# A larger source of zeros, and expert weights that are loaded in three portions beside the scatter

## The chip, the cores and the metric

The kernel runs on one core of a Trainium2 chip. The metric is the device time of one execution in microseconds (us). TensorE (PE), VectorE (DVE), ScalarE (ACT) and GpSimd (POOL) have their own instruction streams; SyncE (SP) computes nothing here and issues plain transfers on one DMA queue (q1), while POOL issues the indirect transfers (scatter with an index per row) on another (q0). Both queues are served by the same 16 DMA engines of the core. Semaphores order the streams; a DMA adds 16 to its semaphore when it has landed.

## The reference

One macaron block on x of 1024 tokens by 256 features, in float32:

```
x = x + 0.5 * ffn(layernorm(x))
x = x + attn(layernorm(x))      # gated linear attention, 2 heads of 128, chunks of 64
x = x + 0.5 * ffn(layernorm(x)) # the same weights again

def ffn(x):
    shared = (silu_and_mul(x @ shared_gate_up_w.T) @ shared_down_w.T) * sigmoid(x @ sgate_w.T)
    topk_w, topk_ids = top_k(softmax(x @ gate_w.T), 4)      # 16 experts
    for e in range(16):
        h = silu_and_mul(x @ w13[e].T)                      # 176 hidden features
        sparse += (h @ w2[e].T) * (weight of e for this token, or 0)
    return shared + sparse
```

## The kernel before, in words

Tokens are sorted to experts through DRAM. A table `slots` of 47 tiles (`TL`) of 128 rows has, for each expert, as many whole tiles as its tokens need; a row (`ROW` = 276 words, 1104 bytes) is a normalized token, its 16 expert weights and its number. The table must be zero where no token is put, so SP first fills it with zeros from an SBUF tile (L256). POOL then scatters the tokens: 32 indirect stores (`dispatch`, L735), one for each of 8 token tiles and 4 choices, each of 128 rows (141,312 bytes), once the fill has landed (`s_fill`) and DVE has worked out the places (`s_pos`, L887). When all 32 have landed (`s_disp`), SP reads the slots back tile by tile (L283), and PE runs the expert products on each: a transpose (L368), the first product (L382), a second transpose (L389), the second product (L400). DVE copies a result to one of four tiles `ys` (L926) and POOL adds it with an indirect accumulating store into one of two DRAM tables `sums`, which SP zeroed before (L263). At the end the sums are read back and added to x.

While the slots are filled and the tokens scattered, PE runs the shared expert in 12 units (L335 and L340 in, L357 out): ten of them ahead of the slots, the last two behind. Units 0 and 1 use the first part of the shared weights; unit 2 waits for the rest (`s_ws2`, L257 and L258). The first product of the first slot waits for all expert weights: four loads of W13 (L260, 4 experts each, 1.44 MB) and one of W2 (L261, 3.15 MB), which count on `s_we` to 80.

SP's stream sets the order of the plain transfers: inputs, first shared weights, the fill, the other shared weights, W13, W2, the two `sums` tables, then the reads of slots. Nothing of this depends on the scatter except the reads. All this is done in the first ffn (f = 0); the second (f = 1), behind the attention, has its weights in SBUF and its tables of zeros written already, and its scatter waits for landing behind the 12th and the 24th store.

Of the kernel before, what the change touches and what calls it, by code (L numbers as in the profile page):

```python
# [13 lines left out]
P = 128  # L14
N = 1024
D = 256
KD = D // P
NT = N // P
HALF = 512
NE, TOPK = 16, 4  # L20
# [10 lines left out]
TL = (TOPK * N + NE * (P - 1)) // P  # L31
SLOTS = TL * P

R_CF, R_ID, ROW = D, D + NE, D + NE + 4

NA = 2
NX, NY = 3, 4

NJ = 6
LAST = FS - (NJ - 1) * P  # L40
# [12 lines left out]
def spread(a, axis, n):  # L53

    a = a.unsqueeze(axis)
    shape = list(a.shape)
    shape[axis] = n
    return a.broadcast_to(shape)


def macaron(nc, x, w13, w2, wsh1, wsh2, wgate, wkqv, woT, normw, consts, iconsts, out):
# [8 lines left out]
    with ctx:  # L70
        ps = ctx.enter_context(nc.psum_tensor("ps", [P, 8, HALF], F32))
        slots_dram = nc.dram_tensor("slots", [SLOTS, ROW], F32, kind="Internal").ap()
        sums_dram = [[nc.dram_tensor(f"sums{f}_{a}", [N + P, D], F32, kind="Internal").ap() for a in range(NA)]
                     for f in range(2)]
# [18 lines left out]
        zeros = sb("zeros", [P, ROW])  # L93
# [37 lines left out]
        def area(at, n):  # L131
            return ar[:, at:at + n]
# [8 lines left out]
        xs_all = sb("xs", [P, NX * ROW])  # L141
        xs = [xs_all[:, i * ROW:(i + 1) * ROW] for i in range(NX)]
        ys = [area(3776 + i * D, D) for i in range(NY)]

        back = sb("back", [P, NT, D])
        acb = [back[:, i * 2 * NA:(i + 1) * 2 * NA, :].rearrange("p (a t) n -> p a t n", a=NA) for i in range(2)]
# [35 lines left out]
        s_cst, s_ics, s_wg, s_ws, s_ws2, s_we, s_wa, s_fill, s_zero, s_zero2, s_out = (  # L182
            sem(n) for n in "s_cst s_ics s_wg s_ws s_ws2 s_we s_wa s_fill s_zero s_zero2 s_out".split())
# [55 lines left out]
        @block.sync  # L239
        def _(sp):  # L240
            def load_x(q):
                sp.dma_start(X[:, 2 * q:2 * q + 2, :], x[:, 2 * q:2 * q + 2, :]).then_inc(s_x[q], 16)

            load_x(0)
            load_x(1)
            sp.dma_start(cst[:, :], consts).then_inc(s_cst, 16)
            sp.dma_start(WG[:, :, :], wgate).then_inc(s_wg, 16)
            load_x(2)
            load_x(3)
            sp.dma_start(ics[:, :], iconsts).then_inc(s_ics, 16)  # L250

            sp.dma_start(WS1[:, :, 0:4, :], wsh1[:, :, 0:4, :]).then_inc(s_ws, 16)
            sp.dma_start(WS2[:, 0:2, :], wsh2[:, 0:2, :]).then_inc(s_ws, 16)
            sp.wait_ge(s_set, 1)

            sp.dma_start(slots_dram.rearrange("(t p) n -> p t n", p=P), spread(zeros[:, :], 1, TL)).then_inc(s_fill, 16)  # L256
            sp.dma_start(WS1[:, :, 4:, :], wsh1[:, :, 4:, :]).then_inc(s_ws2, 16)  # L257
            sp.dma_start(WS2[:, 2:, :], wsh2[:, 2:, :]).then_inc(s_ws2, 16)  # L258
            for e in range(0, NE, 4):
                sp.dma_start(W13[:, e:e + 4, :, :], w13[e:e + 4].rearrange("e k p n -> p e k n")).then_inc(s_we, 16)  # L260
            sp.dma_start(W2[:, :, :, :], w2.rearrange("e c p n -> p e c n")).then_inc(s_we, 16)  # L261
            for a in range(NA):
                sp.dma_start(sums_dram[0][a][:, :].rearrange("(t p) n -> p t n", p=P),  # L263
                             spread(zeros[:, 0:D], 1, NT + 1)).then_inc(s_zero, 16)

            def meanwhile(i):

                if i < KD:
                    sp.dma_start(WA[:, i, :], wkqv[:, i, :]).then_inc(s_wa, 16)
                elif i == KD:  # L270
                    sp.dma_start(WO[:, :, :], woT).then_inc(s_wa, 16)
                elif i == KD + 1:
                    sp.dma_start(nw[:, :], normw).then_inc(s_wa, 16)
                elif i < KD + 2 + NA * (NT + 1):
                    a, t = divmod(i - KD - 2, NT + 1)
                    sp.dma_start(sums_dram[1][a][tok(t), :], zeros[:, 0:D]).then_inc(s_zero2, 16)

            for f in range(2):
                sp.wait_ge(s_disp, 16 * NT * TOPK * (f + 1))
                for i in range(TL):  # L280

                    wait(sp, s_hm, TL * f + i - NX + 1)
                    sp.dma_start(xs[i % NX], slots_dram[tok(i), :]).then_inc(s_xs[i % NX], 16)  # L283
                    if f == 0 and i >= NX:
                        meanwhile(i - NX)
                for a in range(NA):
                    sp.wait_ge(s_sum[a], 16 * turns_of(a) * (f + 1))
                for q in range(NT // 2):
                    wait(sp, s_xu, NT * 2 * f + 2 * q - 2 if q >= 2 else 0)
                    for a in range(NA):  # L290
                        rows = sums_dram[f][a][2 * q * P:(2 * q + 2) * P, :].rearrange("(t p) n -> p t n", p=P)
                        sp.dma_start(acb[q % 2][:, a, :, :], rows).then_inc(s_acb[q % 2], 16)
            for t in range(NT):
                sp.wait_ge(s_xu, 2 * NT + t + 1)
                sp.dma_start(out[tok(t), :], X[:, t, :]).then_inc(s_out, 16)
            sp.wait_ge(s_out, 16 * NT)
# [430 lines left out]
        @block.gpsimd  # L727
        def _(pool):
            def dispatch(f):
                pool.wait_ge(s_ids, 1)  # L730
                pool.wait_ge(s_fill, 16)
                pool.wait_ge(s_pos, f + 1)
                for t in range(NT):
                    for r in range(TOPK):
                        pool.indirect_dma_start(  # L735
                            out=slots_dram[:, :], out_offset=bass.IndirectOffsetOnAxis(ap=pos[:, t, r:r + 1], axis=0),
                            in_=XR[:, t, :], in_offset=None).then_inc(s_disp, 16)
                    if f == 1 and t in (2, 5):

                        pool.wait_ge(s_disp, 16 * TOPK * (NT * f + t + 1))  # L740

            def gather_sums(f):
                pool.wait_ge((s_zero, s_zero2)[f], 16 * NA * (1, NT + 1)[f])
                for i in range(TL):
                    a = i % NA
                    pool.wait_ge(s_y, TL * f + i + 1)

                    wait(pool, s_sum[a], 16 * (turns_of(a) * f + i // NA))
                    pool.indirect_dma_start(  # L749
                        out=sums_dram[f][a][:, :], out_offset=bass.IndirectOffsetOnAxis(ap=idx[:, i:i + 1], axis=0),  # L750
                        in_=ys[i % NY], in_offset=None, compute_op=ALU.add).then_inc(s_sum[a], 16)

            pool.memset(steps[:, :], 1.0).then_inc(a_steps, 1)
            pool.wait_ge(a_steps, 1)
            pool.memset(steps[:, :].rearrange("p (c n) -> p c n", n=CH)[:, :, 0], 0.0).then_inc(a_steps, 1)
            def attention():
                def grown(t):
                    pool.wait_ge(a_e, t // 2 + 1)
                    pool.wait_ge(a_K, t // 4 + 1)
                    wait(pool, a_sc, t - 1)  # L760
                    pool.tensor_tensor(Kg[t % 2][:, :, :], K[:, :, tok(t)], A[:, :, tok(t)], ALU.mult).then_inc(a_kg, 1)

                def decayed(t):
                    pool.wait_ge(a_q, 2 * (t // 4) + 2)
                    wait(pool, a_o, t - 3)
                    pool.tensor_tensor(Qd[t % 4][:, :, :], Q[:, :, tok(t)], E1[:, :, tok(t)], ALU.mult).then_inc(a_qk, 1)

                def squares(t):
                    pool.wait_ge(a_ow, t + 1)
                    wait(pool, f_y, t - 1)  # L770
                    pool.tensor_tensor(Os[t % 2], OT[t % 4][:, :, :], OT[t % 4][:, :, :], ALU.mult).then_inc(f_sq, 1)

                for i in range(NT + 3):
                    if i < NT:
                        grown(i)
                        decayed(i)
                    if i >= 3:
                        squares(i - 3)

            dispatch(0)  # L780
            gather_sums(0)
            attention()
            dispatch(1)
            gather_sums(1)

        @block.vector
        def _(dve):
# [114 lines left out]
            def slots(f):  # L902
# [17 lines left out]

                def result(i):
                    dve.wait_ge(s_l2, TL * f + i + 1)
                    if i >= NY:
                        a = (i - NY) % NA
                        dve.wait_ge(s_sum[a], 16 * (turns_of(a) * f + (i - NY) // NA + 1))
                    dve.tensor_copy(ys[i % NY], ps[:, 2 + i % 2, 0:D]).then_inc(s_y, 1)  # L926

                dve.wait_ge(s_tab, f + 1)
                e = expert(0)
# [36 lines left out]
            def attention():  # L966
# [57 lines left out]
                for i in range(NT + 4):  # L1024
# [12 lines left out]
                    if i >= 4:  # L1037
                        scale(2, i - 4)

            dve.memset(zeros[:, :], 0.0)  # L1040
            dve.memset(warm[:, :], 0.0)
            dve.memset(ones[:, :], 1.0)
# [71 lines left out]
```

## Time and profile before

| what | value |
|---|---|
| three runs | 491.25, 497.65, 501.38 us (median 497.65) |
| profiled execution | 490.67 us |
| its span, first to last instruction | 488.6 us (2.1 us lie around it) |
| PE busy | 446.6 us (91%), mean granted clock 0.962 |
| POOL, DVE, ACT busy | 226.3, 240.3, 120.9 us |
| DMA | 65.44 MB, mean 134 GB/s |

The page of the profile cuts the span into 40 slices of 12.2 us. PE is at nine tenths or more in most of them; the first three have 5, 9 and 7 tenths. The DMA engines are at 7 to 9 tenths in the first six slices, with 258 to 387 GB/s, and fall to about half of that rate when the slots are being worked on. A share above 1.00 in the rows below means that transfers of one engine overlap.

### The profile page before, as it was taken

Reading aid. Unit: us, or ns where it says so; the run is one execution under the profiler, and the core shown is the slowest. Engines: PE = TensorE matmul, PEld = TensorE weight load, DVE = VectorE, ACT = ScalarE, POOL = GpSimd, SP = SyncE. Lnnn points to the kernel's source line nnn. Section 1 sums busy time; section 2 is a strip of 40 time slices with the busy share of each in tenths; the row PEclk is TensorE's granted clock in tenths of the full one; section 3 lists DMA queues with packets and bytes.
Section 4 is the critical chain, followed back from the end, with each engine's and each line's share of the span. In section 5 each row is a group of like instructions: output and inputs, shape, how many; then the busy total and the mean of one; then the engine's idle time right before and its main releaser. Section 6 shows DMA issues by size and latency. Waiting matters only on the chain.

```text
span 488.6 us, 7127 instructions
## 1 busy us (share of the span) xinstructions
PE 446.6 (91%) x1949; PEld 306.0 (63%) x1949; DVE 240.3 (49%) x708; ACT 120.9 (25%) x352; POOL 226.3 (46%) x188
## 2 busy tenths in 40 slices
PE   5979997999999999888969889999799999999980
PEld 3635554677777777544649855655477777777750
DVE  5581122455555555376696568122155555555526
ACT  3300101222222222026637531110122222222200
POOL 0027770456566665500165105666056666656630
PEclk8599999999999999999999999999799999999996
DMA  7999994788876666450000002232256666666646
GB/s 258 340 351 387 335 350 169 182 161 162 164 136 112 114 113 101 55 172 0 1 0 2 1 1 71 97 111 93 58 91 114 103 117 108 111 113 113 88 82 220
DMA packets 56308, 65.44 MB, mean 134 GB/s; under 512 B 5456, under 2 KB 52432, under 8 KB 56272
## 3 DMA queue, kind: packets, MB, share of 16 engines
q1 hardware_dynamic: 39664, 43.62, 30.2%
q0 software_dynamic: 16608, 21.37, 25.7%
q8 instruction: 18, 0.29, 0.2%
q14 instruction: 18, 0.15, 0.1%
HBM read 31.20 MB, written 33.77 MB: 133 GB/s over the span
## 4 chain that ended last, share of the span: by engine, by line
PE 65%; DMA 16%; DVE 8%; SPq 5%; issue 4%; ACT 2%; POOLq 0%; DVEq 0%
PE ps L382 18%; PE ps L400 13%; DMA sums<-ar,idx 11%; PE ps L357 7%; PE ps L335 6%; PE ps L340 5%; SPq L257 4%; PE ps L368 3%; PE ps L389 3%; PE ps L455 3%; DMA WS<-wsh 2%; DMA back<-sums 2%; PE ps L536 1%; DVE ar L983 1%; DVE X L946 1%
## 5 line engine op out<-in xcount | busy, mean ns | idle before, releaser
L749 POOL DMA_INDIRECT sums<-ar,idx x94 | 145.4, 1547 | 117.3 <-DVE ar L926 47.3
L382 PE MATMUL ps<-W,ar 128*128 x376 | 129.5, 467 | 2.8 <-ACT ar L617 2.7
L400 PE MATMUL ps<-W,ar 88*128 x376 | 97.1, 380 | 3.3 <-DVE ar L919 3.3
L735 POOL DMA_INDIRECT slots<-XR,pos x64 | 62.9, 983 | 73.0 <-DMA slots<-zeros 31.2
L913 DVE SCALAR_TENSOR_TENSOR ar<-ps,xs,ar 128x176 f32<-128x176 f32 x94 | 37.7, 401 | 100.7 <-ACT ar L622 100.7
L382 PEld LDWEIGHTS ps<-W,ar 128*128 128x128 f32 x376 | 64.7, 192 | 25.0 <-issue 5.5
L622 ACT ACTIVATE ar<-ps 128x176 f32<-128x176 f32 x94 | 29.8, 318 | 178.2 <-PE ps L382 178.2
L400 PEld LDWEIGHTS ps<-W,ar 88*128 88x128 f32 x376 | 64.0, 190 | 9.8 <-issue 4.6
L926 DVE COPY ar<-ps 128x256 f32<-128x256 f32 x94 | 39.9, 424 | 25.8 <-PE ps L400 17.5
L335 PE MATMUL ps<-XT,WS 128*128 128x512 f32 x96 | 49.2, 637 | 2.9 <-DMA WS<-wsh 2.9
L357 PE MATMUL ps<-WS,ar 128*128 128x256 f32 (+1 forms) x192 | 45.4, 381 | 0.5 <-DVE ar L827 0.5
L357 PEld LDWEIGHTS ps<-WS,ar 128*128 128x128 f32 (+1 forms) x192 | 35.9, 189 | 15.8 <-issue 11.3
L368 PEld LDWEIGHTS ps<-cst,xs 128*128 128x128 f32 x188 | 26.5, 143 | 29.8 <-issue 19.6
L827 DVE TENSOR_TENSOR ar<-ps,ar 128x512 f32<-128x512 f32 x20 | 13.8, 690 | 56.1 <-PE ps L340 52.0
L611 ACT ACTIVATE ar<-ps 128x512 f32<-128x512 f32 (+1 forms) x24 | 14.3, 596 | 106.8 <-PE ps L335 106.8
L368 PE MATMUL ps<-cst,xs 128*128 128x128 f32 x188 | 36.4, 276 | 4.2 <-issue 4.2
L617 ACT ACTIVATE ar<-ps 128x256 f32<-128x256 f32 x94 | 36.1, 384 | 16.1 <-PE ps L368 15.9
L340 PE MATMUL ps<-XT,WS 128*128 128x512 f32 x80 | 38.9, 609 | 0.0
L919 DVE COPY ar<-ps 88x256 f32<-88x256 f32 x94 | 38.6, 410 | 0.1
L389 PE MATMUL ps<-cst,ar 128*88 128x128 f32 x188 | 36.3, 274 | 0.0
L335 PEld LDWEIGHTS ps<-XT,WS 128*128 128x128 f32 x96 | 18.7, 200 | 18.5 <-issue 14.2
L389 PEld LDWEIGHTS ps<-cst,ar 128*88 128x88 f32 x188 | 23.2, 124 | 11.1
(130 smaller groups left out, 389.4 us busy)
## 6 DMA issues: line engine op xcount, KB each, us to landing
xs<-slots SPq DMA_DIRECT2D x94, 138.0 KB
slots<-zeros SPq DMA_DIRECT2D x1, 6486.0 KB, 26.2
W<-w SPq DMA_DIRECT2D x4, 1408.0 KB, 19.5
back<-sums SPq DMA_DIRECT2D x16, 256.0 KB, 3.0
W<-w SPq DMA_DIRECT2D x1, 3072.0 KB, 29.6
sums<-zeros SPq DMA_DIRECT2D x2, 1152.0 KB, 22.8
sums<-zeros SPq DMA_DIRECT2D x18, 128.0 KB, 3.1
sums<-ar,idx POOLq DMA_INDIRECT x94, 4.1
```

The source lines that it names most:

```text
L335: mm = pe.matmul(ps[:, 4 + u % 2, :], WS1[:, k, 2 * j, :], XT[:, k, half(h)], start=k == 0, stop=k == KD - 1)
L340: mm = pe.matmul(ps[:, 6 + u % 2, :], WS1[:, k, 2 * j + 1, :], XT[:, k, half(h)], start=k == 0, stop=k == KD - 1)
L357: mm = pe.matmul(ps[:, 2 * h + i // 2, i % 2 * D:(i % 2 + 1) * D], Hs[u % 2][rows, tok(i)], WS2[rows, j, :], start=first and i % 2 == 0, s ...
L368: mm = pe.transpose(ps[:, i % 2, k * P:(k + 1) * P], xs[i % NX][:, k * P:(k + 1) * P], ident)
L382: mm = pe.matmul(ps[:, 4 + i % 2, 0:2 * FE], xt[i % 2][:, k * P:(k + 1) * P], w, start=k == 0, stop=k == KD - 1)
L389: mm = pe.transpose(ps[0:KE, 6 + i % 2, c * P:(c + 1) * P], hm[i % 2][:, c * KE:(c + 1) * KE], ident)
L400: mm = pe.matmul(ps[:, 2 + i % 2, 0:D], ht[i % 2][:, c * P:(c + 1) * P], w, start=c == 0, stop=c == 1)
L735: pool.indirect_dma_start(out=slots_dram[:, :], out_offset=bass.IndirectOffsetOnAxis(ap=pos[:, t, r:r + 1], axis=0), in_=XR[:, t, :], in_o ...
L749: pool.indirect_dma_start(out=sums_dram[f][a][:, :], out_offset=bass.IndirectOffsetOnAxis(ap=idx[:, i:i + 1], axis=0), in_=ys[i % NY], in_ ...
L913: dve.scalar_tensor_tensor(hm[i % 2], ps[:, 4 + i % 2, FE:2 * FE], row[:, bass.ds(e + R_CF, 1)], sg[i % 2], ALU.mult, ALU.mult).then_inc(s ...
L919: dve.tensor_copy(ht[i % 2], ps[0:KE, 6 + i % 2, 0:D]).then_inc(s_htc, 1)
L926: dve.tensor_copy(ys[i % NY], ps[:, 2 + i % 2, 0:D]).then_inc(s_y, 1)
```

## The change

The zeros of the fill now come from `blank`, 4 rows long (1104 words for each partition), which DVE clears first of all; it lies over the area of the `ys` tiles, so the first result of f = 0 waits until both `sums` tables are zero. The fill gives each partition 47 rows of the table that follow one another, so 4 rows are one piece of 4416 bytes (before: one row, 1104 bytes); the rest of 3 rows is a second DMA. The zeros of `sums` are pieces of 3072 bytes (before 1024). SP loads 8 experts' W13 at once, waits until 12 stores have landed, loads the other 8 and zeroes the first `sums`, waits for 24 stores, loads W2 and zeroes the second. POOL now waits for landing behind the 12th and 24th store in f = 0 too.

```
+        blank = area(3776, ZR * ROW)            # ZR = 4
 @block.sync
-            sp.dma_start(slots_dram.rearrange("(t p) n -> p t n", p=P), spread(zeros[:, :], 1, TL)).then_inc(s_fill, 16)
+            fill = slots_dram.rearrange("(p t) n -> p (t n)", p=P)
+            most = TL // ZR * ZR * ROW
+            sp.dma_start(fill[:, 0:most].rearrange("p (t n) -> p t n", n=ZR * ROW), spread(blank, 1, TL // ZR)).then_inc(s_fill, 16)
+            sp.dma_start(fill[:, most:], blank[:, 0:TL % ZR * ROW]).then_inc(s_fill, 16)
             sp.dma_start(WS1[:, :, 4:, :], wsh1[:, :, 4:, :]).then_inc(s_ws2, 16)
             sp.dma_start(WS2[:, 2:, :], wsh2[:, 2:, :]).then_inc(s_ws2, 16)
-            for e in range(0, NE, 4):
+            def experts_in(e):
                 sp.dma_start(W13[:, e:e + 4, :, :], w13[e:e + 4].rearrange("e k p n -> p e k n")).then_inc(s_we, 16)
+            def no_sums(a):
+                rows = sums_dram[0][a][:, :].rearrange("(p t) n -> p (t n)", p=P).rearrange("p (t n) -> p t n", n=3 * D)
+                sp.dma_start(rows, spread(blank[:, 0:3 * D], 1, (NT + 1) // 3)).then_inc(s_zero, 16)
+            experts_in(0)
+            experts_in(4)
+            sp.wait_ge(s_disp, 16 * TOPK * 3)
+            experts_in(8)
+            experts_in(12)
+            no_sums(0)
+            sp.wait_ge(s_disp, 16 * TOPK * 6)
             sp.dma_start(W2[:, :, :, :], w2.rearrange("e c p n -> p e c n")).then_inc(s_we, 16)
-            for a in range(NA):
-                sp.dma_start(sums_dram[0][a][:, :].rearrange("(t p) n -> p t n", p=P),
-                             spread(zeros[:, 0:D], 1, NT + 1)).then_inc(s_zero, 16)
+            no_sums(1)
 @block.gpsimd, dispatch
-                pool.wait_ge(s_fill, 16)
+                pool.wait_ge(s_fill, 32)
-                    if f == 1 and t in (2, 5):
+                    if t in (2, 5):
                         pool.wait_ge(s_disp, 16 * TOPK * (NT * f + t + 1))
 @block.vector
+                    if f == 0 and i == 0:
+                        dve.wait_ge(s_zero, 16 * NA)      # ahead of the first result
+            dve.memset(blank, 0.0)
             dve.memset(zeros[:, :], 0.0)
```

SP's stream from the fill to the first reads of slots, before (a row is a DMA issue with its line, target, source and shape; `ar` is the area that holds `blank`):

```order
L256 DMA slots<-zeros 128x47x276 [waits s_set]
L257 DMA WS<-wsh 128x2x896
L258 DMA WS<-wsh 128x1024
L260 DMA W<-w 128x8x352 x4
L261 DMA W<-w 96x32x256
L263 DMA sums_0<-zeros 128x9x256
L263 DMA sums_1<-zeros 128x9x256
L283 DMA xs<-slots 128x276 [waits s_disp]
```

The same place in the changed kernel, whose lines are numbered a little higher:

```order
L261 DMA slots<-ar 128x11x1104 [waits s_set]
L262 DMA slots<-ar 128x828
L263 DMA WS<-wsh 128x2x896
L264 DMA WS<-wsh 128x1024
L266 DMA W<-w 128x8x352 x2
L266 DMA W<-w 128x8x352 [waits s_disp]
L266 DMA W<-w 128x8x352
L270 DMA sums_0<-ar 384x1x768
L280 DMA W<-w 96x32x256 [waits s_disp]
L270 DMA sums_1<-ar 384x1x768
L300 DMA xs<-slots 128x276 [waits s_disp]
```

Two waits for the scatter now stand inside the row of loads, W2 has moved behind the first `sums`, and the reads of slots stand behind W2 and the second `sums` as before.

POOL's stream at the start of the scatter in the changed kernel; before, the first row was followed by 31 stores (`x31`) without a wait:

```order
L752 DMA slots<-XR,pos 6016x276 [waits s_pos,s_fill,s_ids]
L752 DMA slots<-XR,pos 6016x276 x11
L752 DMA slots<-XR,pos 6016x276 [waits s_disp]
L752 DMA slots<-XR,pos 6016x276 x11
L752 DMA slots<-XR,pos 6016x276 [waits s_disp]
L752 DMA slots<-XR,pos 6016x276 x7
```

The 13th and the 25th store now each wait for the landing of all before them.

## Rows read from the trace of the kernel before

**Rows 1.** Page, chain that ended last: shares of the span by engine.

```profile
PE 65%; DMA 16%; DVE 8%; SPq 5%; issue 4%; ACT 2%; POOLq 0%; DVEq 0%
```

**Rows 2.** Timeline of SP: start, length, engine, line, operation, target<-source, count.

```profile
5.36 0.61 SPq L256 DMA_DIRECT2D slots<-zeros  x1
6.01 18.00 SPq L257 DMA_DIRECT2D WS<-wsh  x1
...
78.40 0.81 SPq L283 DMA_DIRECT2D xs<-slots  x2
```

**Rows 3.** One line, L256, the fill: from issue to landing.

```profile
DMA to landing us min/median/max: 26.2/26.2/26.2
```

**Rows 4.** Timeline of POOL, f = 0: first and last of 32 stores; brackets: idle before, releaser.

```profile
32.42 1.14 POOL L735 DMA_INDIRECT slots<-XR,pos  x1 [31.21 <-DMA slots<-zeros]
...
72.47 0.96 POOL L735 DMA_INDIRECT slots<-XR,pos  x1 [0.31 <-issue]
```

**Rows 5.** One line, L735, from 30 to 80 us: landing of the 32 stores.

```profile
DMA to landing us min/median/max: 5.3/6.0/7.0
```

**Rows 6.** Timeline of PE, f = 0: unit 2 behind its wait, and the last unit's like products.

```profile
35.16 3.68 PE L335 MATMUL ps<-XT,WS 128*128 128x512 f32 x4 [2.94 <-DMA WS<-wsh]
...
71.75 1.88 PE L335 MATMUL ps<-XT,WS 128*128 128x512 f32 x4
```

**Rows 7.** Stretches: busy of PE, PEld, DVE, ACT, POOL, then clock, DMA share, GB/s.

```profile
20.00:25.00 5.00, 5.00 (x7) 1.99 (x6) 4.43 (x22) 2.15 (x4) 0.00 (x0) 0.50 1.12 339
40.00:45.00 5.00, 5.00 (x17) 3.00 (x16) 0.69 (x1) 0.60 (x1) 3.78 (x5) 1.00 1.05 386
55.00:60.00 5.00, 5.00 (x16) 2.63 (x15) 1.10 (x2) 0.60 (x1) 3.78 (x5) 1.00 1.10 319
70.00:75.00 5.00, 5.00 (x17) 3.04 (x16) 0.69 (x1) 0.60 (x1) 2.82 (x3) 1.00 1.07 388
35.30:38.70 3.40, 3.40 (x5) 1.32 (x6) 1.69 (x3) 0.00 (x0) 2.79 (x3) 0.50 1.07 384
345.90:352.70 6.80, 6.11 (x14) 3.29 (x13) 1.54 (x5) 1.40 (x4) 0.00 (x0) 0.50 0.11 25
```

**Rows 8.** Timeline of PE, f = 0: end of the shared units, first and fifth slot.

```profile
75.18 3.62 PE L357 MATMUL ps<-WS,ar 128*128 128x256 f32 x16
80.69 0.41 PE L368 MATMUL ps<-cst,xs 128*128 128x128 f32 x2 [1.89 <-issue]
...
89.95 0.38 PE L368 MATMUL ps<-cst,xs 128*128 128x128 f32 x2
```

**Rows 9.** Timeline of DVE, f = 0: first clear, first statistics, places.

```profile
0.86 0.29 DVE L1040 MEMSET zeros<- 128x276 f32 x1 [0.86 <-PEq L1107]
...
4.30 0.43 DVE L803 BATCH_NORM_STATS2 st<-X 128x6 f32<-128x256 f32 x1 [1.84 <-DMA X<-x]
...
29.33 0.17 DVE L887 TENSOR_SCALAR pos<-m 128x32 int32<-128x32 f32 x1
```

**Rows 10.** Timelines, f = 1: places; stores 1, 13, 25, 32; the read of slots.

```profile
295.37 0.17 DVE L887 TENSOR_SCALAR pos<-m 128x32 int32<-128x32 f32 x1
...
296.35 1.02 POOL L735 DMA_INDIRECT slots<-XR,pos  x1 [19.82 <-DVE pos L887]
...
313.42 0.97 POOL L735 DMA_INDIRECT slots<-XR,pos  x1 [1.75 <-DMA slots<-XR,pos]
...
330.36 0.97 POOL L735 DMA_INDIRECT slots<-XR,pos  x1 [1.96 <-DMA slots<-XR,pos]
...
339.28 0.97 POOL L735 DMA_INDIRECT slots<-XR,pos  x1 [0.30 <-issue]
...
341.78 1.28 SPq L283 DMA_DIRECT2D xs<-slots  x3
```

**Rows 11.** Timeline of PE, f = 1: first and fifth slot.

```profile
343.98 0.41 PE L368 MATMUL ps<-cst,xs 128*128 128x128 f32 x2 [2.32 <-issue]
...
355.89 0.38 PE L368 MATMUL ps<-cst,xs 128*128 128x128 f32 x2
```

More of the change, by code:

```diff
@@ L37 @@
 NX, NY = 3, 4
+ZR = 4
 NJ = 6
```

## The prediction

> **What bounds the kernel now.** The chain of waits puts 65% of the span on PE and 16% on DMA [rows 1]. So I looked for what stands ahead of PE's work in the stage that the change touches, the first 81 us, and read SP's, POOL's and PE's timelines there. Two things end late. The fill is issued at 5.36 and lands 26.2 later, at 31.57 [rows 2, 3]; POOL begins to scatter at 32.42, and behind the fill in the same queue the second part of the shared weights comes so late that PE stands still for 2.94 us before unit 2 at 35.16 [rows 4, 6]. Then the 32nd store begins at 72.47, SP can read slots at 78.40, and PE turns the first slot at 80.69, 1.89 us after its shared units have ended [rows 2, 4, 8]. So it is the scatter with the read behind it, not PE, that sets the start of the slots, by 1.89 us. From there PE works through 47 slots without a long stop, so what this start loses or wins goes into the end.
>
> The stretches show that the DMA engines have no free time all this while: their share is 1.05 to 1.12 at 20, 40, 55 and 70 us [rows 7]. The rate is 339 GB/s in the fill, 386 with W13 and the stores, 319 with W2 and the stores, 388 with the zeros of `sums` and the stores. A store carries 0.141 MB each 1.29 us (40.05 us for 31 steps [rows 4]), 110 GB/s; so W13 itself moves at 276 GB/s and W2 at 209.
>
> **The larger clear and fill.** DVE's clear of 276 words takes 0.29 us [rows 9]; 1104 words are four times that, 1.16 us. It delays all that waits for DVE's constants to about 2.8 us, ahead of the fill's issue at 5.36 and of the first statistics at 4.30, which waits 1.84 us for x [rows 2, 9]. Cost 0; without that slack it would be 1.16.
>
> The fill is 47 x 128 x 1104 B = 6.64 MB. At 339 GB/s it takes 19.6 us. No row shows a bulk write in pieces of 4416 bytes. The bounds: 339 GB/s, the same as now (no gain), and 388, the best stretch, whose traffic is nearly all writes to DRAM [rows 7]: 17.1 us, 2.5 less. A loss I bound by 0, as the fill writes no more bytes in fewer pieces. I take 388, since that stretch too writes rows to DRAM from SBUF: the fill lands at 29.1. The Trainium skill ("DMA: Bandwidth & Descriptors", section "Where 436 GB/s comes from") puts the limit of transfers between HBM and SBUF at about 358 GB/s for a core; by it the fill would take 18.5 us and gain an estimated 1.0. The stretch at 388 is above that, so the measurement decides here, but the fill itself moves at 339 now, and I keep "hardly faster" as a rival.
>
> **What the earlier fill is worth.** In f = 1 POOL starts 0.81 us after the places are done (295.54 to 296.35 [rows 10]); in f = 0 they are done at 29.50 [rows 9], so POOL can start at 30.31 at the earliest, 2.11 sooner than now; the fill no longer decides. PE's unit 2 starts at about 32.7 in place of 35.16, and without a long stop its products need not run at the half clock (0.50 between 35.3 and 38.7, 3.68 against 1.88 us [rows 6, 7]): PE is free of the shared units at about 74.5 in place of 78.80. This alone brings nothing, as PE then waits for the slots.
>
> **The waits in the scatter.** f = 1 has them, without other traffic: the 13th store begins 17.07 us after the first, the 25th 34.01, the 32nd 42.93, and SP's read 45.43 [rows 10]. In f = 0 now, without waits but with landings of 6.0 us under load [rows 5], the read came 45.98 after the first store. So two waits cost about as much as a loaded last landing. Applied from 30.31: 13th store 47.4, 25th 64.3, 32nd 73.2; the read 75.7 if its landing is as in f = 1, 79.2 if it is as now (5.93 from 72.47 to 78.40).
>
> **The portions, where the change loses.** The loads behind each wait cannot start before it is over.
> - Portion 1 (shared weights, 8 experts): the shared weights now land 3.6 us after the fill (31.57 to 35.16), so at 32.7; two W13 loads of 1.44 MB at 276 GB/s take 5.2 us each: done at 43.2. The 12th store lands only at 47.4. For about 4 us, and the start of the next load, the engines have only stores to move.
> - Portion 2 (8 experts, first `sums`): 2.88 + 1.18 MB and 12 stores of 1.70 MB are 5.8 MB, at 387 GB/s 14.9 us. Released at 47.4, done near 63.4, just as the 24th store lands: the third portion is released at 64.3, and another gap of about 2 us follows.
> - Portion 3 (W2, second `sums`): W2 with the last 8 stores is 3.15 + 1.13 MB at 319 GB/s, 13.4 us; `sums` 1.18 MB at 388, 3.0 us. The reads of slots stand behind them in q1. From SP's issue to PE's first turn are 2.29 us now (78.40 to 80.69 [rows 2, 8]). So PE starts at 64.3 + 13.4 + 3.0 + 2.3 = 83.0, in place of 80.69: 2.3 us later, although the read itself is issued at 75.7 to 79.2. Bounds of portion 3: all of it at 388, 14.1 us, PE at 80.7 (0.0); or released later by a loaded landing (6.0 in place of 2.5), PE at 86.5 (+5.8).
>
> The pieces of 3072 bytes for `sums` gain at most what the fill's do, 0.4 us in all; left out. The first result's wait for both `sums` costs nothing: they are zero before the first slot is read, and that result comes only when four slots have been turned, nearly 9.26 us later [rows 8].
>
> **The clock.** PE would stand still from 74.5 to 83.0. In f = 1, behind a stop of 2.32 us and eight filler products before it, the clock was 0.50 from 345.9 to 352.7, and the fifth slot was turned 11.91 us after the first; in f = 0 it took 9.26 at full clock [rows 7, 8, 11]. Price 2.65 us; bounds 0 and twice that for a stop more than three times as long. I take 2.65.
>
> **Sum.** +2.3 + 2.65 = +5.0 on the profiled execution's 490.67: 495.7 us. That execution is 7.0 us below the median of the three runs (497.65) and just below the lowest (491.25); for a median of runs I add half of the distance, 3.5: 499 us. Nothing else moves: f = 1 had its waits already, and its tables and weights are written as before.
>
> **Rivals**, on the profiled execution's scale.
> 1. *The third portion is in time.* If W2 is slow now only because of the backlog, and the reads start when the stores have landed, PE starts at 75.7 + 2.3 = 78.0, 2.7 earlier, and the clock holds: 488.0. For: landings of 2.5 us without load, and no more wait before unit 2. Against: 5.46 MB would have to pass between 64.3 and 75.7, 479 GB/s, above every row; at 388 the gain is 0. It decides if portion 3 takes under 14 us. A case of 488 to 493; chance 0.22.
> 2. *The fill is hardly faster.* It lands at 31.57, and the stores and both gates come 2.11 later: 495.7 + 2.1 = 497.8. For: the engines are full now at 339 GB/s. Also what would come out if the larger piece were cut up again. Chance 0.18.
> 3. *The 24th store lands under load.* Portion 2 ends at 63.4 and that store starts at about 61.4, so it may take 6.0 and not 2.5: W2 comes 3.5 later, PE at 86.5, 499.2; with the slow fill and a longer half clock 503, clearly slower. Chance 0.10.
>
> My forecast has 0.50. On the scale of runs the cases reach from 488.0 + 2 to 503 + 6: 490 to 509. 2% of the median, 10 us, is about what a measurement of this kernel can tell from no change. Slower by more needs rival 3 with a second mishap or my forecast with twice the clock's price and a high draw of runs: 0.18. Faster by more needs 10 us, beyond rival 1: 0.04. Within: 0.78.
>
> **What the changed profile would show.** The fill's landing near 29 us (32 would be rival 2). POOL's first store near 30.3, released by DVE's places. No wait of over 1 us before unit 2. Two gaps of some 2.8 us from start to start in POOL's row, and SP issuing at about 47 and 64. Dips of the DMA share near 45 and 64. W2 landing near 80, PE's first turn of a slot at 83, behind some 8 us of idle, at the half clock. I am wrong if PE turns the first slot before 80, or if W2 moves much faster than 209 GB/s.

## The result, and the profile after

| | median of runs | range, count | ratio of the runs compared, 95% interval |
|---|---|---|---|
| before | 495.84 us | 491.25 to 501.38, 10 | |
| changed | 502.64 us | 498.52 to 507.84, 10 | 1.0161 [1.0102, 1.022] |

The changed kernel is slower by 1.6%, some 8 us. The medians in the table are of all runs and lie 6.8 us apart; the ratio leaves out of both kernels the runs that are more than 1.5% above the kernel's fastest. The profiled execution after the change took 507.64 us (span 505.6), one of its longer ones; the part of its difference that lies behind the first ffn is treated last in this section, and it is not shown to be an effect of the change.

The timeline of SP in the changed kernel, which answers to [rows 2]; columns are start, length, engine, line, operation, target<-source, count:

```profile
5.37 0.44 SPq L261 DMA_DIRECT2D slots<-ar  x1
5.86 5.69 SPq L262 DMA_DIRECT2D slots<-ar  x1
...
15.67 33.07 SPq L266 DMA_DIRECT2D W<-w  x4
48.78 3.41 SPq L270 DMA_DIRECT2D sums<-ar  x1
65.61 0.34 SPq L280 DMA_DIRECT2D W<-w  x1
66.00 8.71 SPq L270 DMA_DIRECT2D sums<-ar  x1
81.56 1.33 SPq L300 DMA_DIRECT2D xs<-slots  x3
```

The issue of the fill and the shared weights no longer blocks SP until 24 us. The second portion is issued from 47.74 (within the merged row that begins at 15.67), the third from 65.61; the read of slots stands at 81.56 in place of 78.40. POOL's row beside it ([rows 4] before; brackets: idle before, releaser):

```profile
29.83 1.14 POOL L752 DMA_INDIRECT slots<-XR,pos  x1 [28.62 <-DVE pos L904]
...
47.99 0.96 POOL L752 DMA_INDIRECT slots<-XR,pos  x1 [1.76 <-DMA slots<-XR,pos]
...
65.86 0.96 POOL L752 DMA_INDIRECT slots<-XR,pos  x1 [3.00 <-DMA slots<-XR,pos]
...
74.70 0.96 POOL L752 DMA_INDIRECT slots<-XR,pos  x1 [0.30 <-issue]
```

The first store is now released by DVE's places and not by the fill, 2.6 us sooner than at 32.42; the two waits of 1.76 and 3.00 us give that back, and the last store begins 2.2 us later than at 72.47. The last eight land late:

```profile
DMA to landing us min/median/max: 5.9/7.0/8.7
```

PE, for [rows 6, 8]:

```profile
32.01 1.98 PE L352 MATMUL ps<-XT,WS 128*128 128x512 f32 x4 [0.37 <-DMA WS<-wsh]
...
70.35 3.62 PE L374 MATMUL ps<-WS,ar 128*128 128x256 f32 x16
86.38 0.66 PE L385 MATMUL ps<-cst,xs 128*128 128x128 f32 x2 [12.42 <-issue]
...
99.83 0.38 PE L385 MATMUL ps<-cst,xs 128*128 128x128 f32 x2
```

The wait before unit 2 is gone (0.37 in place of 2.94) with the half clock behind it, and PE ends its shared units at 73.96. Then it stands still for 12.42 us. The first slot is turned at 86.38, 5.7 later than at 80.69, and the fifth 13.45 us behind it in place of 9.26. The stretches, for [rows 7] (busy of PE, PEld, DVE, ACT, POOL, then granted clock, DMA share, GB/s), say why:

```profile
10.00:15.00 5.00, 4.33 (x23) 4.22 (x21) 1.93 (x7) 2.05 (x7) 0.00 (x0) 1.00 1.02 414
44.00:48.00 4.00, 4.00 (x14) 2.47 (x13) 0.69 (x1) 0.60 (x1) 1.93 (x3) 1.00 0.28 106
64.00:68.00 4.00, 4.00 (x15) 2.56 (x14) 0.69 (x1) 0.27 (x1) 1.84 (x2) 1.00 0.41 127
68.00:72.00 4.00, 4.00 (x14) 2.42 (x13) 0.69 (x1) 0.60 (x1) 2.95 (x4) 1.00 1.13 196
76.60:97.10 20.50, 9.41 (x20) 5.23 (x21) 1.75 (x6) 1.78 (x5) 0.00 (x0) 0.50 0.63 192
```

The fill runs at 414 GB/s (352 before in the same stretch, 339 in [rows 7]). The clock of 1.00 in its row is not borne out by PE's products: two transposes take 0.67 us there, as before, where the clock of the same stretch is 0.50. The DMA engines, which were full from 20 to 75 us before, fall to a share of 0.28 ahead of the second portion and 0.41 around the release of the third. When W2 starts it moves at only 196 GB/s, although it has the engines to itself: no byte of the five stores issued from 65.86 to 70.91 moves before 72 us. And from 76.6 to 97.1 the clock is 0.50: PE begins the slots at half speed.

At the last sum of the first ffn the changed kernel is 10.3 us behind (timelines of POOL, before and changed):

```profile
203.33 1.55 POOL L749 DMA_INDIRECT sums<-ar,idx  x1 [0.82 <-DVE ar L926]
```

```profile
213.65 1.55 POOL L766 DMA_INDIRECT sums<-ar,idx  x1 [0.78 <-DVE ar L946]
```

The rest of the difference between the two profiles, some 7 us, lies between that sum and the first store of the second ffn: 100.3 us in place of 93.0. Ten further profiles of the experiments below took 93.4 to 100.1 there: 93.6 in a second one of the kernel before (c1), 93.4 and 94.7 in two that have the change's gates (e9, e7), and 96.1 to 98.0 in the three that have none of its waits (e3, e6, e10). So the longer time does not follow the waits. Stretches at half clock fall there in some executions, as this one of the changed kernel; whether they fall more often with the change is not shown:

```profile
291.70:301.90 10.20, 10.12 (x37) 7.51 (x38) 2.71 (x8) 2.28 (x9) 0.00 (x0) 0.50 0.01 2
```

### The profile page after: what moved, and what is told of

Read it like the earlier page. It is cut to its first block, busy times and chain, and to the rows that moved or that the text cites. A ratio compares the mean times of both kernels' runs of the same rounds, so it can differ in the third digit from the quotient of the medians.

```text
span 505.6 us, 7130 instructions
## 1 busy us (share of the span) xinstructions
PE 456.5 (90%) x1949; PEld 312.7 (62%) x1949; DVE 240.1 (47%) x709; ACT 121.6 (24%) x352; POOL 226.7 (45%) x188
## 4 chain that ended last, share of the span: by engine, by line
PE 77%; DMA 8%; DVE 6%; issue 4%; SPq 3%; ACT 2%; POOL 0%; POOLq 0%; DVEq 0%
PE ps L399 24%; PE ps L417 16%; PE ps L374 7%; PE ps L352 6%; PE ps L357 5%; PE ps L385 4%; PE ps L406 4%; DMA WS<-wsh 4%; PE ps L472 3%; DMA back<-sums 2%; PE ps L553 2%; DMA sums<-ar,idx 1%; PE ps L319 1%; SPq L262 1%; PE ps L326 1%
## 5 line engine op out<-in xcount | busy, mean ns | idle before, releaser
L399 PE MATMUL ps<-W,ar 128*128 x376 | 133.1, 478 | 2.6 <-ACT ar L634 2.4
L399 PEld LDWEIGHTS ps<-W,ar 128*128 128x128 f32 x376 | 66.2, 196 | 26.3 <-issue 7.4
L352 PE MATMUL ps<-XT,WS 128*128 128x512 f32 x96 | 47.2, 615 | 0.4 <-DMA WS<-wsh 0.4
L357 PE MATMUL ps<-XT,WS 128*128 128x512 f32 x80 | 37.6, 592 | 0.0
```

Source lines behind the costliest of these rows:

```text
L352: mm = pe.matmul(ps[:, 4 + u % 2, :], WS1[:, k, 2 * j, :], XT[:, k, half(h)], start=k == 0, stop=k == KD - 1)
L357: mm = pe.matmul(ps[:, 6 + u % 2, :], WS1[:, k, 2 * j + 1, :], XT[:, k, half(h)], start=k == 0, stop=k == KD - 1)
L399: mm = pe.matmul(ps[:, 4 + i % 2, 0:2 * FE], xt[i % 2][:, k * P:(k + 1) * P], w, start=k == 0, stop=k == KD - 1)
```

## The experiments

Each ratio is to the kernel before, timed on the same chip in the same job. Because the stretch between the two ffns varies by several us from profile to profile, each verdict rests first on two places of the profile: when PE turns the first slot, and how long the fifth comes behind it. Kernels with the same loads and waits differ in the first slot by 0.2 us (before and c1) to 1.5 us (changed and e4). The gates are SP's two waits inside the row of loads.

| kernel | first slot, us | fifth behind it | ratio, 95% interval |
|---|---|---|---|
| before; again as c1 | 80.69; 80.52 | 9.26; 9.30 | c1: 0.9932 [0.9852, 1.0012] |
| changed | 86.38 | 13.45 | 1.0161 [1.0102, 1.022] |
| e1: no gates on SP | 85.88 | 13.16 | 1.0149 [1.0049, 1.0249] |
| e9: gates, no waits on POOL | 86.97 | 12.54 | 1.0203 [1.0149, 1.0257] |
| e3: neither | 77.92 | 13.22 | 1.0131 [1.0061, 1.0201] |
| e4: changed, with filler on PE | 87.92 | 10.66 | 1.0178 [1.0086, 1.0271] |
| e6: neither, with filler | 78.38 | 9.25 | 0.9952 [0.9879, 1.0025] |
| e8: changed, with the old fill | 89.39 | 13.12 | 1.0265 [1.0176, 1.0355] |
| e5: changed, W2 in long rows | 90.43 | 10.98 | 1.0178 [1.0087, 1.0269] |
| e7: changed, W2 on 128 partitions | 87.30 | 12.43 | 1.0131 [1.0039, 1.0224] |
| e10: e6 with more filler in f = 1 | 78.44 | 9.26 | 0.9926 [0.9874, 0.9978] |

Theory A: holding back the loads costs, as the DMA engines run dry. Theory B: the waits in the scatter cost. Theory C: PE's idle time costs again through its clock. Theory D: W2 is slow by itself.

### e1: no gates on SP

```
-            sp.wait_ge(s_disp, 16 * TOPK * 3)
...
-            sp.wait_ge(s_disp, 16 * TOPK * 6)
```

> The changed kernel without SP's two waits: all loads stand in the queue at once again, and only POOL's two waits and the larger zeros are left. If holding back the loads is what costs (theory A), W2 lands by about 72 us instead of 83, but the 12th and 24th store now land under load, 6 us in place of 2.5 to 3.7, so the 13th begins near 50, the 25th near 70, the last lands near 82: PE turns the first slot near 84 instead of 86.4, 2 us sooner, no more. If the gates are harmless and the waits in the scatter are all (theory B), the first slot stays at 86 or moves later. If the price is W2's own slowness (theory D), W2 takes some 15 us here too, but beside the stores, and costs nothing.

POOL's timeline, 1st, 13th and 25th store:

```profile
30.16 1.14 POOL L750 DMA_INDIRECT slots<-XR,pos  x1 [28.95 <-DVE pos L902]
...
51.72 0.96 POOL L750 DMA_INDIRECT slots<-XR,pos  x1 [5.15 <-DMA slots<-XR,pos]
...
72.24 0.96 POOL L750 DMA_INDIRECT slots<-XR,pos  x1 [5.63 <-DMA slots<-XR,pos]
```

W2 landed at 70.6, 12.5 us sooner than in the changed kernel (83.1), and it bought half a microsecond. The waits now last 5.15 and 5.63 us in place of 1.76 and 3.00, since the stores land under load, and the read of slots came at 83.61. A expected 84 for the first slot, B 86 or later; at 85.88 the run does not choose between them. It shows that POOL's waits alone, with all loads early, are enough for the whole delay.

### e3: neither kind of wait

```
-            sp.wait_ge(s_disp, 16 * TOPK * 3)
...
-            sp.wait_ge(s_disp, 16 * TOPK * 6)
...
-                    if t in (2, 5):
+                    if f == 1 and t in (2, 5):
```

> The changed kernel without SP's two waits and without POOL's two waits in the first ffn: the larger zeros and the order of the loads alone. Theory A and B together: the scatter starts near 29.8 us, its last store near 70, lands near 76, PE turns the first slot near 78, 2.5 us ahead of the kernel before (80.7) and 8 ahead of the changed one; the shared units end near 74, so PE stands still for 4 us and the clock may fall (fifth slot 9.3 to 12 us behind the first). In time 2 to 3 us below the kernel before. If the larger zeros cost something that was not seen, the first slot comes no sooner than 80.7.

PE's timeline, first, second and fifth slot, and the clock of the stretch behind:

```profile
77.92 0.41 PE L383 MATMUL ps<-cst,xs 128*128 128x128 f32 x2 [3.54 <-issue]
...
81.45 0.63 PE L383 MATMUL ps<-cst,xs 128*128 128x128 f32 x2
...
91.14 0.38 PE L383 MATMUL ps<-cst,xs 128*128 128x128 f32 x2
```

```profile
78.20:88.40 10.20, 8.89 (x20) 4.96 (x19) 1.54 (x5) 1.78 (x5) 0.00 (x0) 0.50 0.31 80
```

The larger zeros bring the first slot forward by 2.8 us, as expected to a tenth. It is not kept: a stop of 3.54 us puts PE at half clock for 10.2 us, the second slot comes 3.53 us behind the first in place of some 2.3, and at the last sum (204.75) the kernel is 1.4 us behind the one before, 0.7 behind its second profile. The time, 500.63 against 495.31, is worse than that, and by the ratio alone e3 (1.0131) and the changed kernel (1.0161) cannot be told apart; the profiled execution (496.62) was the fastest of its five, and what the others lost more is not seen.

### e9: the gates without POOL's waits

```
-            sp.wait_ge(s_disp, 16 * TOPK * 3)
+            sp.wait_ge(s_third[0], 16 * THIRD[0])
...
-            sp.wait_ge(s_disp, 16 * TOPK * 6)
+            sp.wait_ge(s_third[1], 16 * THIRD[1])
...
-                        in_=XR[:, t, :], in_offset=None).then_inc(s_disp, 16)
-                    if t in (2, 5):
+                        in_=XR[:, t, :], in_offset=None).then_inc(s_third[t // 3], 16)
+                    if f == 1 and t in (2, 5):
```

> The changed kernel with SP's two gates and without POOL's two waits in the first ffn: the stores count on three semaphores, one for the first 12, the next 12 and the last 8, so that SP can wait for a third of them while POOL goes on. Theory A (either kind of wait is enough to cost what both cost): the stores run in one row from 30 to 71 us; the first gate opens near 48, the second near 65, W2 lands near 82 and PE turns the first slot at 85 to 86, as in the changed kernel (86.4) and in the one with POOL's waits alone (85.9), in place of 78 with neither. Theory B (the waits in the scatter are what costs): the first slot comes at 78 to 80.

SP's timeline:

```profile
48.08 1.08 SPq L268 DMA_DIRECT2D W<-w  x2
49.20 4.95 SPq L272 DMA_DIRECT2D sums<-ar  x1
66.33 0.34 SPq L282 DMA_DIRECT2D W<-w  x1
66.72 8.31 SPq L272 DMA_DIRECT2D sums<-ar  x1
78.49 1.35 SPq L303 DMA_DIRECT2D xs<-slots  x3
```

The last store begins at 70.94, 3.8 us sooner than in the changed kernel, and SP issues the reads at 78.49; yet PE turns the first slot at 86.97, because the reads stand in the queue behind W2 and the second `sums`, issued from 66.33, and land only 8.4 us after their issue. B falls as the sole cause, and A holds as it was put for this run: either kind of wait alone costs 8.0 to 9.1 us against neither (85.88 and 86.97 against 77.92), and both together no more. Each shuts off the other's way out: without gates the stores wait under load, without waits the reads queue behind late loads.

### e4 and e6: filler on PE

In e4 the changed kernel, in e6 the kernel of e3, run products on constants between the shared units and the first slot (n = 52 and 16):

```
+                if f == 0:
+                    keep_warm(n, 6)
                 if f == 1:
                     keep_warm(8, 6)
```

> The changed kernel with 52 filler products on PE between the shared units and the first slot of the first ffn (11.8 us at full clock), so that PE does not stand still there. Clock theory (C): the first slot is still turned near 86.4 us, the fifth 9.3 us behind it instead of 13.45, and the time falls by 4 us against the changed kernel. If the slow first slots have another cause (late weights, late reads), the fifth stays 13 us behind the first and the time stays.

> Larger zeros alone (neither SP's nor POOL's waits in the first ffn), with 16 filler products on PE (3.6 us) between the shared units and the first slot. Clock theory (C): the first slot is turned at 77.9 us as without the filler, the fifth 9.3 us behind it in place of 13.2; last sum of the first ffn near 201 us, 2.8 us ahead of the kernel before, and the time 2 to 3 us below it if the rest is chance (N), 0 to 2 above it if the attention's loss belongs to the larger zeros (S). If the clock is not held by fillers: fifth slot 13 us behind the first, time as without them.

PE in e4, from the filler to the fifth slot:

```profile
74.47 11.17 PE L319 MATMUL ps<-warm 128*128 128x512 bf16 x50
87.92 0.41 PE L385 MATMUL ps<-cst,xs 128*128 128x128 f32 x2 [2.28 <-issue]
...
98.58 0.38 PE L385 MATMUL ps<-cst,xs 128*128 128x128 f32 x2
```

The filler ended 2.28 us too soon. The slots still gained 2.8 of the 4.2 us that the half clock had cost. In time e4 shows no gain (505.23 us); its first slot came 1.5 us later than the changed kernel's, and the expected 4 us were not there, so for the time this run is inconclusive. In e6 the filler closes the gap:

```profile
74.18 3.62 PE L317 MATMUL ps<-warm 128*128 128x512 bf16 x16
78.38 0.41 PE L383 MATMUL ps<-cst,xs 128*128 128x128 f32 x2 [0.58 <-issue]
...
87.63 0.38 PE L383 MATMUL ps<-cst,xs 128*128 128x128 f32 x2
```

```profile
78.20:88.40 10.20, 8.50 (x37) 5.70 (x38) 3.12 (x11) 2.76 (x9) 0.79 (x1) 1.00 0.52 143
```

The same stretch that e3 passed at 0.50 is at 1.00, the fifth slot comes 9.25 us behind the first, and the last sum falls at 201.56, 1.8 to 2.5 us ahead of the two profiles of the kernel before. As e6 and e3 differ in the filler alone, C is shown for the first ffn. The ratio of 0.995 agrees with 2.5 us, but its interval takes in 1. In time the waits show between e4 and e6, which both have filler ahead of the first slot: 1.0178 and 0.9952, with intervals that do not meet.

### e8: the old fill behind the gates

```
-            sp.dma_start(fill[:, 0:most].rearrange("p (t n) -> p t n", n=ZR * ROW), spread(blank, 1, TL // ZR)).then_inc(s_fill, 16)
-            sp.dma_start(fill[:, most:], blank[:, 0:TL % ZR * ROW]).then_inc(s_fill, 16)
+            sp.dma_start(slots_dram.rearrange("(t p) n -> p t n", p=P), spread(zeros[:, :], 1, TL)).then_inc(s_fill, 16)
```

> The changed kernel with the fill of the kernel before (rows of 1104 bytes from the small tile); gates, waits and the larger zeros for the sums stay. Theory A: the fill lands at 31.6 us in place of 28.6, the first store begins at 32.4 in place of 29.8, both gates open 2.6 us later, and the first slot is turned near 89 us; PE stands still for 3 us before unit 2 again. Time 1 to 3 us above the changed kernel. If the larger fill is worth nothing behind the gates, the first slot stays at 86.4.

POOL and PE:

```profile
32.70 1.90 POOL L749 DMA_INDIRECT slots<-XR,pos  x1 [31.50 <-DMA slots<-zeros]
```

```profile
89.39 0.66 PE L382 MATMUL ps<-cst,xs 128*128 128x128 f32 x2 [8.77 <-issue]
```

As expected: first store 2.9 us later than in the changed kernel, first slot 3.0 later. The larger fill is worth some 3 us with the gates as without (2.8); the first slot alone, which varies by up to 1.5 us, would be a weaker sign of it than the first store. The change is a gain of that size and a loss of 8 to 9 in one.

### e5 and e7: W2's own rate

e5 stores W2 on the host as partition, expert, half, column, so that a partition's 32 KB follow one another; e7 pads it:

```
-            sp.dma_start(W2[:, :, :, :], w2.rearrange("e c p n -> p e c n")).then_inc(s_we, 16)
+            sp.dma_start(W2[:, :, :, :], w2).then_inc(s_we, 16)
```

```
-KR = 96
+KR = 128
```

> The changed kernel with W2 laid out on the host so that each partition's 32 KB follow one another; same bytes, same waits, same order. If W2's own rate is part of the price (theory D: in pieces of 1024 bytes it moves at about 200 GB/s even while no store runs), it lands 12 us after its issue in place of 17.5, the last 8 stores land sooner too, and PE turns the first slot near 82 instead of 86.4. If only the gates count (A), W2 still waits for the 24th store and the first slot moves by less than 1 us.

> The changed kernel with W2 padded to 128 partitions instead of 96 (4.19 MB in place of 3.15; the added rows are never read). Laid out in long pieces, W2 still took 17.2 us from issue to landing, so the length of its pieces is not its price. If it is the 96 partitions (theory D2), it now moves like W13 at 276 to 390 GB/s and lands 12 to 15 us after its issue although it is a third larger, the last store lands sooner, and the first slot is turned at 83 to 85 us in place of 86.4. If W2 is slow for another reason, it takes a third longer (23 us) and the first slot comes at 91.

W2 from issue to landing, of the changed kernel, of e5 and of e7:

```profile
W<-w SPq DMA_DIRECT2D x1, 3072.0 KB, 17.5
```

```profile
W<-w SPq DMA_DIRECT2D x1, 3072.0 KB, 17.1
```

```profile
W<-w SPq DMA_DIRECT2D x1, 4096.0 KB, 17.8
```

Longer pieces change nothing for W2 and harm the scatter, whose last store landed at 88.1: the first slot came at 90.43, against both expectations. With 128 partitions a third more bytes take the same time. The stretch from 68 to 72 us, nearly all W2, moves 291 GB/s in place of 196, and the next, with stores beside it, 396 in place of 339:

```profile
68.00:72.00 4.00, 4.00 (x13) 2.01 (x12) 0.44 (x1) 0.60 (x1) 3.09 (x4) 1.00 0.94 291
72.00:76.00 4.00, 2.92 (x14) 2.24 (x12) 1.29 (x4) 0.00 (x0) 3.09 (x4) 1.00 1.06 396
```

So W2's low rate goes with its 96 partitions, but the cure costs as much as it brings, and the landing of 12 to 15 us that e7 was to show did not come. D is a property of this load that both kernels have. That it costs only where W2 is the last thing to be loaded is argued, not shown: no run loads W2 faster without more bytes.

### c1: the kernel before, again

> The kernel before, unchanged, as a second profile of it. The run with neither kind of wait turned its first slot 2.8 us sooner than the kernel before and still took 5 us more in time; 1.5 us of that are seen at the end of the first slots, the rest lies in the attention, where one profile of the kernel before has no stretch at half clock and the others have two or three. If those stretches fall on the kernel before too (theory N, chance), this profile shows some between 205 and 296 us and takes 95 to 100 us from the last sum of the first ffn to the first store of the second in place of 93.0; the ratio is 1.00 within 0.7%. If they belong to the change (theory S), this profile has none there and takes 93 us again.

First slot 80.52, fifth 9.30 behind it; from the last sum of the first ffn to the first store of the second 93.6 us, though with two short stretches at half clock. That is not the 95 to 100 that chance (N) predicted, nor the clean 93 of (S), so this run does not decide. e9 and e7, which have the change's gates and took 93.4 and 94.7, speak for N: the change does not force the stretches. But stretches of 6.8 us and more are in neither profile of the kernel before and in seven of the other ten, so a lesser form of S stays open. The ratio of the kernel to itself, 0.9932 [0.9852, 1.0012], shows how far chance goes in four runs.

### e10: filler in both ffns, none of the waits

e6 with 15 in place of 8 filler products in the second ffn.

> Larger zeros without any of the waits, 16 filler products ahead of the first slot in the first ffn and 15 in place of 8 in the second. It is to beat both kernels: theory C says the first slot of the first ffn at 78.4 us and the fifth 9.3 behind it (80.7 and 9.3 before), and in the second ffn the fifth 9.3 behind the first in every profile, where it is 9.2 to 11.9 with eight fillers. Time 2 to 4 us under the kernel before (ratio 0.992 to 0.996); if the clock in the second ffn does not hang on the fillers, ratio 0.995 as with 16 fillers in the first alone, or 1.00.

PE in the second ffn, for [rows 11]:

```profile
344.38 3.40 PE L317 MATMUL ps<-warm 128*128 128x512 bf16 x15
347.88 0.41 PE L383 MATMUL ps<-cst,xs 128*128 128x128 f32 x2
...
357.13 0.38 PE L383 MATMUL ps<-cst,xs 128*128 128x128 f32 x2
```

No gap is left ahead of the first slot, and the fifth comes 9.25 us behind it (11.91 in [rows 11]). But c1 (9.25) and e1 (9.26) came as close with eight products, so this one profile does not show that the seven further ones do it. The ratio to the kernel before, 0.9926 [0.9874, 0.9978], is clear of 1, some 3.6 us. How much of it the second filler brings alone cannot be told from e6's 0.9952.

## Why the prediction was right, and where its steps were off

The forecast was slower by 1.0% on the profiled execution, 499 us in a range of 490 to 509; measured are 1.6% and 502.64. The range is wide enough to hold rivals 1 and 2 as well, so that the time fell into it says little; the places in the profile decide. They show the mechanism that was forecast, with three terms too small (the waits, the third portion and the clock) and the fill's gain, which bounds nothing, too small as well. That PE waits 1.89 us for the first slot before the change does not hold in every execution: in c1 its shared units end only at the first slot, 80.52.

- *The fill.* Forecast to land at 29.1, landed at 28.0 and, its second part, 28.6: 414 GB/s in place of the 388 taken. Rival 2 fell; e8 gives the fill's worth. The Trainium skill ("DMA: Bandwidth & Descriptors", section "Where 436 GB/s comes from") puts the limit between HBM and SBUF at about 358 GB/s for a core; this stretch moved 414, so the measurement decides.
- *Start of the scatter and PE's shared units.* 30.31 forecast, 29.83 measured, released by the places as said; unit 2 without a long stop, PE free at 73.96 (74.5 forecast).
- *The waits.* 13th store 47.4, measured 47.99; 25th 64.3, measured 65.86. The second wait was priced from the unloaded second ffn; the 24th store still met the end of the second portion, landed in 3.7 us, and POOL stood idle for 3.0 us and not 1.96. The prediction's end of that portion, 63.4, does not follow from its own terms, as 47.4 and 14.9 make 62.3; from 62 to 64 us the engines still moved 382 GB/s.
- *The third portion* is the term that was mis-sized. Forecast: 18.7 us from its release to the first slot, 64.3 to 83.0. Measured: 65.61 to 86.38, 20.8 us. The working took 319 GB/s for W2 and the stores together; from 68 to 72 us only 196 GB/s moved, all of it W2's, W2 landed at 83.1 where 80 was expected, and the stores landed in 5.9 to 8.7 us. So the reads were issued at 81.56 and not at 75.7 to 79.2; the path was the one forecast, as they still stood behind the second `sums`, which landed at 86.0. With the release 1.3 us late this makes +5.7 where +2.3 was said, the upper bound that the text kept (+5.8).
- *The clock.* Forecast 2.65, measured 4.2 (13.45 against 9.26): the stop was 12.42 us long and the half clock lasted 20.5 us, over half of it idle, in place of 6.8. The bound of twice 2.65 held.
- *Costs at zero.* The clear of 1104 words and the first result's wait are not seen: the first statistics (4.06) and SP's fill (5.37) come no later than before, and the slots run at their pace behind the fifth (113.8 us from it to the last sum, 113.4 before).
- *Rival 1* fell on its own terms: nothing moved at 479 GB/s. What it hoped for exists, but only without any of the waits: 78.0 forecast there, 77.92 in e3.
- *Rival 3* named 86.5 for the first slot, and 86.38 came, but by luck: its late landing added 1.2 us of the 3.5 that it named (3.7 in place of 2.5), and the rest is the slow third portion.

The sum at the last sum of the first ffn was to be +5.0 and is +10.3 in the profile; the compared times show some 8 us.

## What to carry to other kernels

Where the DMA engines were full without a break up to the point that bounds the stage, waits that held loads back did not win time: they took no bytes away and added gaps. A wait for landing looked cheap in the quiet trace of the second ffn (1.75 and 1.96 us), and yet either kind of wait alone cost 8 to 9 us beside the loads; cost such a wait under the load that will be there. And a start that comes earlier leaves PE idle longer, which it may pay back at half clock, as in e3: ask what keeps it busy until then.

## What was not expected of the hardware

W2's load on 96 partitions moved 196 GB/s with the DMA share at 1.13 and no store moving beside it; the same 3 MB took as long in pieces of 32 KB (17.1 us), and on 128 partitions 4 MB took 17.8 us. Stores that met it landed in up to 8.7 us, and in e5 the last landed 12.7 us after its issue (75.4 to 88.1). A stop of 3.54 us was followed by 10.2 us at half clock, one of 1.89 us in [rows 8] by none. A stop of 2.3 us ahead of the slots of the second ffn cost 2.65 us in [rows 11] and nothing in e5 (2.34 us, the fifth slot 9.25 behind the first).
